# Delta rule: the three doubling levels in small TensorE tiles, with a new order of the step

### What does this kernel compute?

```python
qkv = silu(_causal_depthwise_conv(hidden_states @ W_qkv, conv_w))      # 4 taps
q = _l2norm(q) * DK ** (-0.5);  k = _l2norm(k)
def step(S, inp):
    qt, kt, vt, gt, bt = inp
    S = S * jnp.exp(gt)[..., None, None]
    v_old = jnp.einsum('bhk,bhkv->bhv', kt, S)
    delta = (vt - v_old) * bt[..., None]
    S = S + jnp.einsum('bhk,bhv->bhkv', kt, delta)
    ot = jnp.einsum('bhk,bhkv->bhv', qt, S)
    return (S, ot)
o = o * silu(gate);  o = o * rsqrt(mean(o * o) + EPS) * o_norm_w;  o = o @ W_o
```

### What was edited?

Each level is computed in the small blocks that can be other than zero, with weights of 32 x 32 (levels 4 and 5) or 64 x 64 (level 6) at a tile position of the array, all four units in one batch. The masks of levels 5 and 6 go, and VectorE copies the transposes. The sums of squares of k move from ScalarE (with an accumulated sum) to one square on ScalarE and a reduction on VectorE; the sums of squares of q move to bank 1. All engines get a new order of the step, and the hardware loops announce their return branch (`hint_back_edge`).

```diff
+        def rounds(engine, n):
+            return nc.Fori(0, n, engines=bass.OrderedEngineSet([engine.engine]), hint_back_edge=True)
...
@@ TensorE
+                def tile(dst, at, n, lhs, rhs, k, m):
+                    for u in range(U):
+                        last = nc.tensor.matmul(dst[m:m + lhs.shape[-1], at + u * n:at + (u + 1) * n], lhs[:, u], rhs[:, u],
+                                                start=True, stop=True, tile_position=(k, m))
+                    return last
...
                 def multiply_at(s, c, l):
...
+                        for r in range(0, P, 32):
+                            last = tile(bank[2], 0, 32, A[r:r + 32, :, r:r + 32], T[r:r + 32, :, r:r + 32], r, r)
+                    elif l == 5:
+                        pe.wait_ge(t_copied.sem, t_copied.step(s, 1))
+                        settled()
+                        for r in (0, 64):
+                            last = tile(bank[3], 0, 32, A[r:r + 32, :, r + 32:r + 64], T6[r:r + 32, :, 0:32], r, r + 32)
+                    else:
+                        pe.wait_ge(t_copied.sem, t_copied.step(s, 2))
+                        pe.wait_ge(x_copied.sem, x_copied.step(s, 1))
+                        settled()
+                        last = tile(bank[2], 0, 64, A[0:64, :, 64:P], T6[0:64], 0, 64)
+                    last.then_inc(at_ready.sem, 1)
                 def multiply_tx(s, c, l):
...
+                    if l == 4:
+                        for r in (0, 32, 64):
+                            tile(bank[3], 2 * P, 32, x[r:r + 32, :, r:r + 32], Lv[r:r + 32], r, r)
+                        for r in range(0, P, 32):
+                            last = tile(bank[2], 2 * P, 32, Lv[r:r + 32], x[r:r + 32, :, r:r + 32], r, r)
+                    elif l == 5:
+                        tile(bank[3], P, 32, x[32:64, :, 32:64], W5[32:64], 32, 32)
+                        for r in (0, 64):
+                            last = tile(bank[3], P, 32, W5[r + 32:r + 64], x[r + 32:r + 64, :, r + 32:r + 64], r + 32, r)
+                    else:
+                        last = tile(bank[2], 0, 64, W6[64:P], x[64:P, :, 64:P], 64, 0)
+                    last.then_inc(tx_ready.sem, 1)
...
-                with pe.Fori(0, HP) as q:
+                with rounds(pe, HP) as q:
...
                         project(s, c, 0, next_W)
+                        turn_k(s, c)
                         solve(s, c)
                         project_gate(s, c, s, 32 * (q + 2) if c == 2 else None)
                         outputs_of_y(s, c)
-                        turn_k(s, c)
+                        sum_squares(s)
                         state_of_y(s, c)
-                        sum_squares(s)
+                        multiply_at(s, c, 4)
                         project(s, c, 1, next_W)
-                        multiply_at(s, c, 4)
+                        multiply_tx(s, c, 4)
                         sum_decays(s, c, q + 1 if c == NC - 1 else q)
                         turn_v(s)
-                        multiply_tx(s, c, 4)
                         project(s, c, 2, next_W)
+                        multiply_at(s, c, 5)
                         multiply_kq(s, c)
-                        multiply_at(s, c, 5)
+                        multiply_tx(s, c, 5)
                         project(s, c, 3, next_W)
-                        multiply_tx(s, c, 5)
-                        turn_z(s, exp_ready.after(s))
                         multiply_at(s, c, 6)
                         project(s, c, 4, next_W)
+                        turn_z(s, exp_ready.after(s))
+                        project(s, c, 5, next_W)
+                        multiply_tx(s, c, 6)
                         output(s, 16 * (q + 2) if c == 2 else None)
-                        multiply_tx(s, c, 6)
-                        project(s, c, 5, next_W)
@@ VectorE
+                def sum_k(s):
+                    dve.wait_ge(k_squared.sem, k_squared.after(s))
+                    dve.wait_ge(ss_copied.sem, ss_copied.before(s))
+                    nc.vector.tensor_reduce(ssk[:], Ksq[:], AX.X, ALU.add).then_inc(k_summed.sem, 1)
+                def copy_product(s, l):
+                    dve.wait_ge(at_ready.sem, at_ready.step(s, l - FIRST + 1))
+                    if l == 4:
+                        ins = nc.vector.tensor_tensor(Lv[:], bank[2][:, 0:P].rearrange("p (u n) -> p u n", u=U),
+                                                      mask32[:].rearrange("p (a n) -> p a n", a=1).broadcast_to([P, U, 32]), ALU.mult)
+                    elif l == 5:
+                        ins = nc.vector.tensor_copy(W5[:], bank[3][:, 0:P].rearrange("p (u n) -> p u n", u=U))
+                    else:
+                        ins = nc.vector.tensor_copy(W6[64:P], bank[2][64:P, 0:U * 64].rearrange("p (u n) -> p u n", u=U))
+                    ins.then_inc(masked.sem, 1)
+                def copy_t(s, l):
...
                         weigh_y(s, c)
+                        sum_o(s)
+                        sum_k(s)
+                        copy_norms(s)
                         update_state(s)
-                        sum_o(s)
-                        copy_norms(s)
+                        copy_product(s, 4)
                         gate_o(s)
-                        mask_level(s, 4)
+                        copy_t(s, 4)
                         convolve(s, 1)
                         scale_v(s, c)
+                        copy_product(s, 5)
                         convolve(s, 2)
-                        mask_level(s, 5)
+                        copy_t(s, 5)
+                        copy_product(s, 6)
                         make_am(s, c)
                         convolve(s, 3)
-                        mask_level(s, 6)
                         convolve(s, 4)
                         add_out(s, c)
@@ ScalarE
                         copy_y(s)
+                        copy_k(s, c)
                         v_to_silu(s)
                         gate_to_silu(s)
-                        copy_k(s, c)
-                        sum_k(s, c)
+                        square_k(s, c)
                         first_tap(s, 1, qk_silu.after(s))
+                        copy_x(s, c, 4)
                         square_z(s)
+                        first_tap(s, 2, qk_silu.after(s))
                         exp_decays(s)
-                        copy_level(s, c, 4)
-                        first_tap(s, 2, qk_silu.after(s))
+                        first_tap(s, 3, qk_silu.after(s))
                         scale_z(s)
-                        first_tap(s, 3, qk_silu.after(s))
-                        copy_level(s, c, 5)
+                        copy_x(s, c, 5)
+                        first_tap(s, 4, v_silu.after(s))
                         copy_zt(s)
-                        first_tap(s, 4, v_silu.after(s))
-                        copy_level(s, c, 6)
+                        copy_x(s, c, 6)
@@ GpSimd
-                        base_case(s, 1, BLK // 2)
+                        base_case(s, 1, 8)
                         norms(s)
                         keep_rq(s, c)
+                        base_case(s, 8, 11)
                         out_factors(s, c)
-                        weights(s, c)
-                        base_case(s, BLK // 2, BLK - 1)
+                        base_case(s, 11, BLK - 1)
                         base_out(s)
                         unit_diagonal(s, c)
+                        weights(s, c)
```

More of the change, by code:

```diff
@@ L236, in delta_rule @@
 def delta_rule(nc, tools, bank, cst, X, Xc, Acc, A_qkv, A_ab, A_conv, A_alog, A_dt, A_onorm, A_wo):
-    ident, half, cumsum_mask, ones, ident16, causal16, level_masks = cst
+    ident, half, cumsum_mask, ones, ident16, causal16, level_mask = cst
     with ExitStack() as ctx:
@@ L270, in delta_rule @@
         rq = sb("rq", [P, RING, U])
-        Lv = sb("Lv", [P, SOLVED, U, P])
+        Lv = sb("Lv", [P, U, 32])
+        T6 = sb("T6", [P, U, 64])
+        W5 = sb("W5", [P, U, 32])
+        W6 = sb("W6", [P, U, 64])
+        mask32 = sb("mask32", [P, 32])
         S = sb("S", [P, U, P])
@@ L293, in delta_rule @@
         rows_set = sem("rows_set")
+        mask_steps = sem("mask_steps")
         with ExitStack() as ctx1, nc.Block() as block:
@@ L327, in _ @@
                     nc.gpsimd.memset(t[:, 2:RING], 0.0)
-                for t in (S, vecB, Acc, Tm, vecB_all):
+                for t in (S, vecB, Acc, Tm, T6, vecB_all):
                     ins = nc.gpsimd.memset(t[:], 0.0)
                 ins.then_inc(rows_cleared, 1)
-                for l in range(SOLVED):
-                    nc.gpsimd.tensor_copy(Lv[:, l, :, :], ident[:].rearrange("p (a n) -> p a n", a=1).broadcast_to([P, U, P]))
             @block.tensor
@@ L388, in _ @@
                 nc.vector.memset(Sel[:, H:H + 2, :], 0.0)
+                lm = level_mask[:].rearrange("p (m n) -> p m n", n=BLK)
+                for m in range(1, 4):
```

(130 more changed lines are left out.)

### What did one profiled run look like?

The page is one execution under the profiler, slowest core; times in us unless marked ns, Lnnn a source line. Parts: engine busy times, 40 slices in busy tenths (PEclk is TensorE's granted clock), DMA queues, the critical chain, the costliest instruction groups (busy, mean ns, idle before and its releaser), DMA issues. The chain is left out here.

```text
span 3129.1 us, 56290 instructions
## 1 busy us (share of the span) xinstructions
PE 2743.3 (88%) x16071; PEld 2121.3 (68%) x16071; DVE 1800.6 (58%) x4601; ACT 1457.5 (47%) x4052; POOL 1021.4 (33%) x3016
## 2 busy tenths in 40 slices
PE   3999999999999999999999759683999963799995
PEld 3798998998989989989899635441333322455553
DVE  3666666666667666667676341354665656434335
ACT  1676666666666667666666411032545531011110
POOL 2455554555555555555555220100000002000001
PEclk7999999999999999999999879895999986899998
DMA  1111111111111111111111010102222303000000
GB/s 47 39 43 47 42 43 39 42 46 43 35 47 42 46 37 42 46 43 36 47 43 39 16 42 0 37 0 31 38 42 47 51 12 103 1 0 0 0 0 27
DMA packets 253715, 108.20 MB, mean 35 GB/s; under 512 B 119392, under 2 KB 245728, under 8 KB 253376
## 3 DMA queue, kind: packets, MB, share of 16 engines
q1 hardware_dynamic: 253376, 104.30, 14.3%
HBM read 63.68 MB, written 23.59 MB: 28 GB/s over the span
## 5 line engine op out<-in xcount | busy, mean ns | idle before, releaser
L964 DVE SCALAR_TENSOR_TENSOR dr_conv<-PS,dr_cw,dr_conv 128x256 f32<-128x256 f32 x1185 | 571.8, 483 | 316.7 <-ACT dr_conv L818 288.5
L1097 PE MATMUL PS<-Xc,dr_Wp 128*128 128x262 f32 x1584 | 441.4, 401 | 24.3 <-DMA dr_cw<-in_conv_w 19.7
L818 ACT ACTIVATE dr_conv<-PS,dr_cw 128x256 f32<-128x256 f32 x395 | 191.5, 485 | 289.6 <-PE PS L1097 265.5
L1980 PE MATMUL PS<-XT,ex_W 128*128 x640 | 289.9, 597 | 30.7 <-PEq L1967 30.7
L1097 PEld LDWEIGHTS PS<-Xc,dr_Wp 128*128 128x128 f32 x1584 | 275.3, 194 | 54.9 <-DMA dr_cw<-in_conv_w 21.3
L1230 PE MATMUL PS<-dr_Xm,dr_Lv 128*128 128x64 f32 x1560 | 268.0, 274 | 0.0
L196 POOL TENSOR_TENSOR n_rstd<-n_rstd,half 128x16 f32<-128x16 f32 x4 | 11.6, 2896 | 779.5 <-DVE n_rstd L165 779.5
L1774 DVE TENSOR_REDUCE at_mx<-PS 128x1 f32<-128x128 f32 (+7 forms) x256 | 180.7, 751 | 123.9 <-PE PS L1649 123.9
L726 POOL TENSOR_TENSOR dr_Db<-dr_Db,dr_Dm 32x14 f32<-32x14 f32 (+6 forms) x896 | 228.4, 255 | 70.6
L1755 ACT ACTIVATE at_PT<-PS 128x512 f32<-128x512 f32 (+3 forms) x384 | 169.9, 488 | 170.9 <-PE PS L1676 133.0
L722 POOL TENSOR_TENSOR dr_Dm<-dr_Db 32x14 f32<-32x14 f32 (+6 forms) x896 | 224.6, 251 | 60.1
(11 more groups left out here) (233 smaller groups left out, 5773.4 us busy)
## 6 DMA issues: line engine op xcount, KB each, us to landing
dr_am<-dr_AM SPq DMA_DIRECT2D x64, 256.0 KB, 2.3
dr_Tm<-dr_t SPq DMA_DIRECT2D x64, 256.0 KB, 2.9
dr_Xm<-dr_x SPq DMA_DIRECT2D x64, 256.0 KB, 3.5
dr_Wp<-in_L_W_qkv SPq DMA_DIRECT2D x96, 64.0 KB, 1.9
at_qs<-at_QP SPq DMA_DIRECT2D x96, 64.0 KB
at_ks<-at_QP SPq DMA_DIRECT2D x96, 64.0 KB
ex_W<-in_w SPq DMA_DIRECT2D x1, 2560.0 KB, 15.6
dr_Wg<-in_L_W_ab SPq DMA_DIRECT2D x18, 128.0 KB, 3.4
```

Of the source, the lines that this page charges most:

```text
L818: nc.scalar.activation(conv[:, kind, hh::2, :], bank[i % 2][:, 0:B * CW].rearrange("p (b n) -> p b n", b=B)[:, :, 0:P], ACT.Copy, scale=cw ...
L964: ins = nc.vector.scalar_tensor_tensor(out, src[:, :, j:j + P], cw[:, hh, kind, j:j + 1], out, ALU.mult, ALU.add)
L1097: last = nc.tensor.matmul(bank[i % 2][:, 0:B * CW].rearrange("p (b n) -> p b n", b=B), Wp[:, k, kind, hh, :], Xc[:, (c + 2) % NC, k, :, :] ...
L1980: last = nc.tensor.matmul(bk[:], w[:, k, e, :], XT[:, k, ds(n * 4 * P, 4 * P)], start=(k == 0), stop=(k == KD - 1))
```

### How fast was the old version?

| what | value |
|---|---|
| time, median of 3 (lowest to highest) | 3133.55 us (3131.15 to 3133.93) |
| the profiled execution's own time; its span | 3131.31 us; 3129.1 us |
| busy shares of the span: PE, PEld, DVE, ACT, POOL | 88%, 68%, 58%, 47%, 33% |
| from 1000 to 1200 us, inside the loop: PE, PEld, DVE, ACT, POOL busy | 194.74, 181.64, 132.19, 132.85, 108.88 us of 200 |
| granted TensorE clock there | 0.98 of full speed |
| the loop's steps | TensorE starts `meet_state` at 1079.43 and 1105.20 us, one step later; the loop fills the span up to about 1.78 ms |

### Did it help?

The kernel now needs 3.1% more time.

The changed kernel takes 3228.3 us (median; 3225.47 to 3233.23) against 3132.35 us: 1.0308 times as long, 95% interval 1.029 to 1.0326. It is slower by 96 us. TensorE reaches the transposes behind the delta rule 98.1 us later (1924.04 us, before 1825.95 us), and 93 us of it lie between the first and the 65th start of `meet_state`: the whole difference is in the loop.

The account below looks back on a forecast made before the run. TensorE was taken to bound the loop: 1.1 us saved in each of 64 steps gives 70 us, the returns about 25, together 95 us faster. Going a little lower for overlapping tiles, it predicted 3020 us, range 2900 to 3130.

Parts of the forecast that it names:

- The limit: In the loop TensorE is the limit, busy 194.74 of 200 us, others at most 133; what leaves it shortens the step.
- The saving of the small tiles: Per loop step on TensorE: 64 full-width records, 6.7 us, become 144 small ones, 4.8 us, saving 1.9 us.
- The allowance of 0.8 us for order and shape: Per loop step, 0.8 us off the 1.9: level 6's product ahead of `make_am`, and tile-shape changes maybe draining the array.
- The return branch: At the loop's return: announcing it gives back most of 4.4 us in seven returns, about 25 us.
- the strongest way to the other side: Loop step: small records cost about 0.06 us, 144 take 8.6, TensorE waits 1 us more; about 3200 us; slower had 0.13.

### Why was the prediction wrong?

The forecast was 3020 us (2900 to 3130), faster than the 3132.35 us before; the changed kernel took 3228.3 us.

**The main cause.** The change made TensorE stand idle for about 2 us in each step, and in most steps its granted clock fell to the lower level behind that. On TensorE the step's last projection was moved ahead of level 6's second product and the output projection; it needs the fourth convolution, which VectorE runs behind level 6's product and `make_am`. So TensorE has two small groups to do while VectorE has 3.5 us of work, and it waits 115.2 us in the 64 steps, longest 1.8 us. Moving that projection back, in one line, took the kernel from 3228.3 to 3095.96 us; moving the convolution ahead of `make_am` instead took it to 3120.94 us. That the clock nearly doubles the price of the wait (1.5 us a step on top of 2.0) was shown by filling the gap with useless products: the order and the tiles stayed, the loop's mean granted clock went from 0.94 to 1.00, and the time fell to 3150.52 us. The Trainium skill, page "TensorE: Matmul & The Clock Gate", section "What's actually happening", says that the throttled state is the default and activity releases it. The trace agrees, with 0.50 behind the idle stretch and 1.00 with the stretch filled.

**The step that failed.** The prediction set aside 0.8 us a step for the new order and the change of tile shapes together, and nothing for the clock. The order alone costs 2.3 us, what comes with the shapes 0.7, and the lower clock behind the wait 1.5: about 4.5 us a step against a saving of 2.2 on the records themselves.

**The sum, term by term.**

- *The limit.* The prediction held that TensorE is the limit (194.74 of 200 us, no other engine more than 133), and that what leaves its stream shortens the step until a new wait takes its place. Right, but it also held that VectorE and ScalarE have slack, and for the wait that does not follow from busy times. VectorE's busy time is about 18 us of a 25.6 us step after, far from full, and it still set the pace: what counted was the order of its work between level 6's product and the fourth convolution, 1104.04 to about 1107.5 us. A busy share does not tell that. VectorE even stands idle for 1.40 us just ahead of that stretch, since level 6's product, which it waits for, now stands ahead of `make_am`; `make_am` ahead of the product was not tried.
- *The saving of the small tiles, 6.7 - 4.8 = 1.9 us a step.* Nearly right in size. From start to start the six groups of 144 records take 0.82, 1.29, 0.52, 0.67, 0.60 and 0.61 us, 4.5 us in all (about 26 ns for a record of level 4's first product, 75 ns for one of the 16 that are 64 wide). The 1.29 is 1.51 less 0.22 us for a product in between, whose record the trace lacks. The reason given, that a record's spacing shrinks by as much as its weight load, is not tested by the size alone. The groups just ahead of small ones take longer, about 0.7 us a step in all: a projection there lasts 1.08 us from start to start, elsewhere 0.94. The change of tile shape is one possible reason; the semaphore increment that the changed kernel puts ahead of each small group is another, and no run separates them. So 1.5 us of the 6.7 are saved.
- *The allowance of 0.8 us for order and shape.* Mis-sized: the order costs 2.3 us (2.0 for the convolution; 0.3 is put down to ScalarE's scaling ahead of `turn_z`, which ends 0.14 us before the transposes start) and what comes with the shapes 0.7. The place of the wait was named, its size was not read: `make_am` (1.65 us before, 1.66 after) and three passes of the convolution (0.48 each) could have been summed against 0.94 us of projection and 0.44 of transposes. With both terms the undisturbed step is 24.77 - 1.5 + 2.3 = 25.6 us; the trace has 25.58.
- *The clock.* Missing. It is the largest term: 64 steps average 27.09 us, 1.51 more than the undisturbed one, 97 us in all (3 us of it are waits for weights). That a wait of TensorE can bring the lower clock was there to be read before: behind the 4.4 us at the return branch the next 16 records took 3.76 us where 1.95 is usual. For waits as short as 1.8 us no row of the kernel before shows it.
- *The return branch, 25 us.* Too small: announced alone in the kernel before it gave 42 us (3092.07 us), since it takes the lower clock behind the wait away as well. At each of the seven returns TensorE waits 4.1 to 4.7 us for nothing that the profile shows, and not at all with the announcement. The Trainium skill, page "Runtime: NRT & Kernel Launch", section "Instruction fetch mechanics", says that a taken branch whose target lies outside the current two-page window forces a fetch of that page before execution can go on. The wait fits that, but no run here shows what it is spent on.

Summed for the 64 steps of the loop: returns -55 us (with waits for weights that lay there), undisturbed steps +52 us (0.81 each), clock +97 us: about +93 us, as measured from the first to the 65th step's start. As the strongest way to the other side the prediction named small records of 0.06 us each and 1 us of new wait a step, about 3200 us. That is near the time by luck. By its own terms the sum is about 3290 us: 8.6 - 6.7 + 1 us in each of 64 steps, less 25 us for the returns. And only half of the reason is right: the new order did make TensorE wait, but the small records cost 31 ns on average and not 60, and the clock is not in it.

**What the small tiles are worth is left open.** With the wait removed on TensorE's side the kernel takes 3095.96 us, no less than the kernel before with only the announced branch, 3092.07 us. The usual step is 0.5 us shorter, 33 us over the loop, and it is lost again in waits for the weights of the next heads (36.8 us, against 8.9) and the lower clock in those steps. Among the four kernels with small tiles these waits grow as the usual step shrinks: 3 us in the changed kernel (27.2 us a step), 12 with the gap filled (25.59), 36.8 with the projection moved back (24.26), 53 with the convolution ahead of `make_am` (24.02). That fits a TensorE that comes ahead of its loads, but it is argued, not shown: small tiles in the old order of all engines, and earlier weight loads, were not tried.

### What carries over to other kernels?

Where each engine runs a fixed order, price a reordering by the waits that it makes: for each piece moved, sum what the other engine does between the two semaphores and set it against the work left to hide it, whatever the busy shares are. An idle stretch of TensorE can cost more than its length: here 2.0 us of wait cost 1.5 us more on average in slower products behind it, so a short stall in every step outweighed the 1.5 us saved in every step. And a faster bottleneck engine may meet loads that were early enough before: look at what was ready with little to spare.

### What did the hardware show that was not expected?

- Useless products in a gap made the kernel 78 us faster (3228.3 to 3150.52 us), through the clock: its mean over the loop went from 0.94 to 1.00, and the undisturbed step stayed at 25.59 us.
- The granted clock is not lowered by every such gap: the last three steps of the loop have the same wait of 1.80 us and stay at 1.00 (25.58 or 25.59 us each), while the usual step falls to 0.50 for 3.4 us. What tells them apart was not found out.
- Announcing the return of a loop of eight unrolled steps was worth 42 us for seven returns, 6 us each, where the recorded waits are 4.3 us each.
